# Clearing a stage's semaphores by runs of numbers instead of one by one

### What is the reference?

```python
x = x + _L0_xattn_ref(_layernorm(x, axis=-1), ctx_1024, mask_BxS2_bf1, ...)   # 16 heads of 128, 8 key heads
x = x + _L0_attn_ref(_layernorm(x, axis=-1), ...)                             # 16 heads of 16
x = x + _L0_ffn_ref(_layernorm(x, axis=-1), ...)                              # 64 experts, top 8, capacity 64
x = x + _L1_xattn_ref(_layernorm(x, axis=-1), ctx_1024, ...)                  # with RMS norm of q and k
x = x + _L1_attn_ref(_layernorm(x, axis=-1), ...)                             # weights as fp4 codes and scales
x = x + _L1_ffn_ref(_layernorm(x, axis=-1), ...)                              # 8 experts, top 2, gelu
return x
```

### Which lines change?

`sem_clear` takes a range of numbers as well as one semaphore. A new method sorts the stage's semaphore numbers and returns the unbroken runs among them as ranges; the short block clears one run per instruction. The block and its barriers stay.

```diff
+    def runs(self):
+
+        numbers = sorted(handle.num for handle in self.sems)
+        firsts = [n for n in numbers if n - 1 not in numbers]
+        lasts = [n for n in numbers if n + 1 not in numbers]
+        return [range(a, b + 1) for a, b in zip(firsts, lasts)]
+
     def block(self):
 
         with self.nc.Block() as block:
             @block.sync
             def _(sp):
-                for handle in self.sems:
-                    sp.sem_clear(handle)
+                for run in self.runs():
+                    sp.sem_clear(run)
         return self.ctx.enter_context(self.nc.Block())
```

### What does the profiler show before the change?

One profiled execution on the slowest core, in us unless ns is written; L12 is line 12 of the kernel. 1 busy time (PEld: TensorE's weight loads), 2 busy tenths in 40 slices (PEclk: granted clock), 3 DMA queues, 4 the chain that ended last, 5 costly groups with the idle time before them and its releaser, 6 DMA issues. The chain is left out here.

```text
span 2711.5 us, 56681 instructions
## 1 busy us (share of the span) xinstructions
PE 2552.4 (94%) x16582; PEld 1911.9 (71%) x16582; DVE 1351.5 (50%) x4801; ACT 1271.0 (47%) x5190; POOL 769.8 (28%) x979
## 2 busy tenths in 40 slices
PE   6999999989999989997899999999969999999888
PEld 5888888878544434444567877777758888888767
DVE  3555555546577744443444544444424444444434
ACT  2555555544466656664366555566512222222142
POOL 1323323237355520003232333331051111111122
PEclk8999999999899989998899999999989999999999
DMA  5322222110510014422354443332370000000033
GB/s 179 79 62 63 67 65 67 52 41 0 164 47 2 1 56 131 128 68 58 86 142 125 110 109 95 104 109 71 128 180 31 8 6 6 8 8 8 8 87 123
DMA packets 176277, 195.19 MB, mean 72 GB/s; under 512 B 39993, under 2 KB 141687, under 8 KB 175378
## 3 DMA queue, kind: packets, MB, share of 16 engines
q1 hardware_dynamic: 146146, 157.65, 19.8%
q0 software_dynamic: 17744, 32.60, 4.9%
q10 hardware_dynamic: 12256, 3.44, 0.8%
HBM read 150.44 MB, written 56.62 MB: 76 GB/s over the span
## 5 line engine op out<-in xcount | busy, mean ns | idle before, releaser
L2284 PE MATMUL sa_work_ps<-sa_xnT,all_big 128*128 128x128 f32 x2048 | 245.2, 282 | 17.6 <-POOL all_big L2619 6.8
L231 PE MATMUL rt_kn_key_ps<-moe_w_wk,all_big 128*128 128x512 f32 x560 | 253.9, 605 | 7.1 <-remote 4.2
L2284 PEld LDWEIGHTS sa_work_ps<-sa_xnT,all_big 128*128 128x128 f32 x2048 | 240.2, 198 | 21.2 <-POOL all_big L2619 7.1
L718 ACT ACTIVATE xa_probsT<-xa_probsT_ps 128x256 f32<-128x256 f32 x512 | 191.4, 374 | 98.5 <-PE xa_probsT_ps L583 93.0
L563 PE MATMUL xa_misc_ps<-xa_xnT,cross_folded 128*128 128x256 f32 x1024 | 233.2, 382 | 0.7 <-ACT xa_xnT L684 0.7
L606 PE MATMUL xa_misc_ps<-cross_folded,xa_mixT 128*128 128x256 f32 x1024 | 229.3, 379 | 0.0
L563 PEld LDWEIGHTS xa_misc_ps<-xa_xnT,cross_folded 128*128 128x128 f32 x1024 | 196.2, 192 | 31.8 <-ACT xa_misc_ps L693 3.3
L2377 ACT ACTIVATE sa_kT<-sa_work_ps,sa_bias_k 128x128 f32<-128x128 f32 x256 | 73.2, 368 | 303.1 <-PE sa_work_ps L2284 303.1
L606 PEld LDWEIGHTS xa_misc_ps<-cross_folded,xa_mixT 128*128 128x128 f32 x1024 | 194.6, 190 | 26.5
L583 PE MATMUL xa_probsT_ps<-all_ident,xa_probs 128*128 128x128 f32 x1024 | 197.1, 274 | 4.8 <-DVE xa_probs L844 3.6
L231 PEld LDWEIGHTS rt_kn_key_ps<-moe_w_wk,all_big 128*128 128x128 f32 x560 | 104.8, 193 | 130.8 <-issue 109.5
(11 more groups left out here) (395 smaller groups left out, 5049.8 us busy)
## 6 DMA issues: line engine op xcount, KB each, us to landing
all_big<-rk SPq DMA_DIRECT2D x256, 128.5 KB
xa_pair<-pairs SPq DMA_DIRECT2D x64, 256.5 KB, 14.1
pairs<-all_big SPq DMA_DIRECT2D x64, 128.5 KB, 2.9
moe_w_wk<-in_ctx_dram SPq DMA_DIRECT2D x64, 128.0 KB, 2.5
pairs<-xa_keys SPq DMA_DIRECT2D x64, 128.0 KB
cross_folded<-in_L_ffn_w_gate_dram SPq DMA_DIRECT2D x32, 192.0 KB, 2.5
cross_folded<-in_L_ffn_w_up_dram SPq DMA_DIRECT2D x32, 192.0 KB, 2.7
ff_rows<-pairs SPq DMA_DIRECT2D x35, 128.0 KB, 2.0
```

The lines of the kernel that those rows point to most:

```text
L231: pe.matmul(self.key_ps[m % self.banks][0:n, :], self.ctxT[:, c * P:c * P + n], self.wk[:, q * 512:(q + 1) * 512], start=True, stop=True). ...
L718: act.activation(probsT[:, b % 2, :, r * P:(r + 1) * P], probsT_ps[s % 2][:, 0:KB * P].rearrange("p (k n) -> p k n", k=KB), ACT.Copy).then ...
L2284: ins = pe.matmul(ps[:, j, :], w[:, c, h * HD:(h + 1) * HD], xnT[:, c, :], start=(c == 0), stop=(c == NC - 1))
```

### How long did it take before?

| | |
|---|---|
| median of 3 runs | 2687.45 us (2682.81 to 2689.44) |
| span of the profiled execution | 2711.5 us |
| TensorE (PE) matmuls | 2552.4 us busy, 94% of the span |
| VectorE (DVE) | 1351.5 us, 50% |
| ScalarE (ACT) | 1271.0 us, 47% |
| GpSimd (POOL) | 769.8 us, 28% |
| instructions | 56681 |

### Did it help?

Run time went down by 0.74%.

The changed kernel takes 2666.54 us (median of 4 runs, 2662.16 to 2668.49) beside 2686.34 us for the kernel before (4 runs, 2682.81 to 2689.44). The ratio is 0.9926 with a 95% interval of 0.9912 to 0.9940: 19.8 us less, 0.74%; by the interval, 16.1 to 23.6 us less. The forecast was 2667 us.

A forecast was written before the change was run, and what follows sets the result against it. TensorE, 94% busy, bounds the stages, SyncE's clears the gaps between them. Removing 22.4 us, adding back about 1.5 and losing a little to prefetches gives about 20.5 us less: 2667 us, range 2660 to 2676.

The forecast's parts named there:

- the standstill between stages: Between stages all engines wait at the short block's barrier while SyncE clears; before cross attention 0 nothing works for 4.4 us.
- The price of a clear: In the short blocks between barriers, one SyncE clear costs 55 to 63 ns, about 60, though shown with 25 ns.
- nothing behind the barrier absorbs the gain: All 22.4 us of clears are on the path; the next stage's loads and first work move up together.
- The 0.4 us that the forecast took off for prefetches: After the barriers, a little of the gain may be lost to prefetches that land no earlier.
- The part left over: In the short blocks one clear per run remains: perhaps 15 to 40 in all, 1 to 2.4 us, about 1.5 added back.
- The rival that the forecast named: Range clears walk their semaphores at 60 ns each, so time stays about 2687 us; chance of within 0.3% was 0.12.

### Why was the prediction right?

The forecast was 2667 us and 20.5 us less; measured were 2666.54 us and 19.8 us less. The main cause is that SyncE's clears stood between two barriers of all engines, so that their whole time was a standstill of the kernel: 373 single clears held the nine short blocks for 21.89 us, 18 clears of runs hold them for 1.75 us, and the difference of 20.1 us lies at the measured 19.8 us (16.1 to 23.6 us by the interval, so that the agreement to 0.3 us is partly luck).

- That the standstill between stages, not TensorE at its 94%, sets the time here: right. TensorE's gap before cross attention 0 fell from 8.47 to 4.69 us, 3.78 us, with the block's own 3.77 us (3.94 to 0.17). With every clear issued twice it was 11.85 us. At the eight boundaries behind the first stage TensorE's gaps add up to 45.4 us before, 26.0 us with the change and 67.3 us with every clear twice.
- The price of a clear, taken as 60 ns from the spacing of the barrier's ends and not as the 25 ns shown for the instruction: right. It is 21.89 us / 373 = 59 ns. (One slip on the way: 0.6 to 0.7 us for the 12 clears of the first stage is 50 to 58 ns, not 55; the trace has 0.71 us, 59 ns.) With every clear issued twice the kernel took 21.9 us more than the kernel before in the same series of runs, the same 59 ns. The Trainium skill says the same of the view, on its page "Perfetto Trace Analysis", section "Sequencer-only Instruction (DRAIN, etc)": the profile reports such an instruction's execution alone, without fetch, decode and the push of its update. The trace agrees that a part is not shown: most durations are 25 to 30 ns, most starts 53 to 59 ns apart. How the hidden part divides, no run here shows.
- That all of it is on the path and nothing behind the barrier absorbs the gain: right. The blocks shrank by 20.1 us and the time by 19.8 us. With 355 single clears put back at the end of SyncE's own work, where it waits for the others, the ratio to the kernel before was 0.9921 (0.9926 with the change alone). The clears took SyncE 21.7 us there and cost nothing that could be measured, with up to some 4 us left open by the interval. So it is the place and not the count. The 0.4 us that the forecast took off for prefetches is too small for these runs to tell.
- The part left over, forecast as 15 to 40 clears with 1 to 2.4 us: 18 clears, 1.75 us. The middle estimate of 1.5 us was 0.25 us low.
- The rival that the forecast named, that the clear of a range walks through its semaphores at 60 ns each: refuted. The clear of 59 numbers is shown with 126 ns in the changed kernel, and its short block took 0.17 us in place of 3.94. A range is not free of length either: with each run's clear issued as often as the run has numbers, 373 instructions held the blocks for 39.99 us and the kernel was 16.9 us slower than before. What the change lives on is 18 instructions in place of 373, at about 97 ns (1.75 us / 18, with the way to the barrier) in place of 59.
- TensorE's granted clock has no term in the forecast. Before cross attention 0 it gave nothing back: the first four matmuls after the gap take 1.11 us after 8.47 us of standstill, 1.12 after 4.69, and 1.11 after 11.85, at a granted clock of 0.50 (1.2 GHz) in all three. Before self attention 0 it gave back a little: with the gap down from 2.73 to 1.12 us, the first sixteen matmuls ran at 1.00 (2.4 GHz) in place of 0.50 and took 3.42 us in place of 4.56. With every clear twice and a gap of 4.94 us they took 4.32 us at 0.54. What the clock is worth over all nine stages is not shown; beside blocks that shrank by 20.1 us, the 16.1 to 23.6 us of the interval leave a few microseconds either way.

The two profiled executions differ by 44.7 us, more than twice the gain. The rest, 24.6 us, is not the change's: it comes from routing and the second folding, which took 274.20 and 86.10 us in the profiled execution of before, 263.65 and 69.20 us in that of the changed kernel, and 263.10 and 68.40 us in the kernel with every clear twice, which has the same clears and more. (These two stages make 27.45 us of difference between the first two; the other stages took about 2.8 us of it back.) What stalled in that one execution was not tried.

### What carries over to other kernels?

Look for work that one engine does between two barriers: none of its time is hidden, and it is no engine's busy time on the page. Price sequencer instructions by the distance of their starts, or of the barrier's ends, not by the duration shown; then issue fewer of them there, or move them to where their engine waits anyway. And check a profile's span against the timed runs before spans are subtracted: here 20 of 44.7 us were the change.

### What did the runs show that was not expected?

- A clear over a run costs by its length, but little: 30 to 48 ns shown for short runs, 126 ns for 59 numbers; repeated, 150 to 153 ns from one to the next in place of 53 to 59 ns.
- The single clears are not quite evenly spaced: in cross attention 0 two starts lie 467 ns apart in the kernel before, between the 51st and the 52nd clear of the program; it is 482 ns between the 51st and the 52nd with every clear twice, and 561 ns with the runs repeated. So its 59 clears took 67 ns each (3.94 us / 59) where seven of the nine stages come to 55 to 59; the last experts, at 64, have one such pause too, of 432 ns. With every clear twice the 51st instruction clears another semaphore than before, so it is not a certain semaphore that pauses. With every clear twice four more pauses of 366 to 420 ns stand in other stages, and none in the last experts. What causes them was not tried.
- The kernel before took 2686.34 us in the first series of runs and 2678.43 us in the second, 0.3% apart, as much as 40% of the gain; only runs of the same series could be subtracted.
